# Straight-line passes, nine bursts per head and a later inversion in an attention and feed-forward kernel

## The edit

All loops over passes on the five engines are written out. A head has the bursts 2, 2, 1, 2, 2, 2, 1, 2, 2 in place of 2, 1, 2, 2, 1, 2, 1, 2, 2, 1. The feed-forward lies in 84 visits per pass in place of 72: a sum of the second layer in 7 visits in place of 6, one of the third in 4 in place of 3. The projection moves from the seventh burst of a pass to the fifth. VectorE inverts the sums of a pass's last head in the first four bursts of the next pass, as it does for the other heads, and no longer at the end of the pass.

```diff
-ACT_TURN = 25
...
-PROJECT_AT = 6
-BURSTS = (2, 1, 2, 2, 1) * 2
+PROJECT_AT = 4
+BURSTS = (2, 2, 1, 2, 2, 2, 1, 2, 2)
...
 def visits():
-    weights = [3, 3, 2] * (BURSTS.count(2) * HEADS)
-    counts = [[1, 2] * (FT // 2), [6] * FT, [3] * TT]
+    weights = [1] * (3 * BURSTS.count(2) * HEADS)
+    counts = [[1, 2] * (FT // 2), [7] * FT, [4] * TT]
...
-            for r in range(CB):
-                one_pass(0, r, False)
-            with sp.Fori(1, B - 1) as b:
+            for b in range(B):
                 for r in range(CB):
-                    one_pass(b, r, False)
-            for r in range(CB):
-                one_pass(B - 1, r, r == CB - 1)
+                    one_pass(b, r, b == B - 1 and r == CB - 1)
...
-            for s in range(ACT_TURN):
-                exponentials(0, s)
-            with act.Fori(0, PASSES - 1) as i:
-                for s in range(ACT_TURN, STEPS + ACT_TURN):
+            for i in range(PASSES):
+                for s in range(STEPS):
                     exponentials(i, s)
-            for s in range(ACT_TURN, STEPS):
-                exponentials(PASSES - 1, s)
...
-            with pe.Fori(0, CB) as i:
-                one_pass(i, False)
-            with pe.Fori(CB, PASSES - 1) as i:
-                one_pass(i, True)
-            one_pass(PASSES - 1, True, last=True)
+            for i in range(PASSES):
+                one_pass(i, i >= CB, last=i == PASSES - 1)
...
-            with pool.Fori(0, PASSES) as i:
+            for i in range(PASSES):
                 one_pass(i)
...
-                    if j > 0 and piece < PIECES:
-                        invert(i, j - 1, piece)
+                    if HEADS * i + j > 0 and piece < PIECES:
+                        invert(*((i, j - 1) if j > 0 else (i - 1, HEADS - 1)), piece)
                     if first <= SPLIT_AT < ended and not last:
                         split(i + 1)
-                for piece in range(PIECES):
-                    invert(i, HEADS - 1, piece)
...
-            with dve.Fori(0, CB) as i:
-                one_pass(i, False)
-            with dve.Fori(CB, PASSES - 1) as i:
-                one_pass(i, True)
-            one_pass(PASSES - 1, True, last=True)
+            for i in range(PASSES):
+                one_pass(i, i >= CB, last=i == PASSES - 1)
+            for piece in range(PIECES):
+                invert(PASSES - 1, HEADS - 1, piece)
```

More of the change, by code:

```diff
@@ L802, in one_pass @@
                 i = CB * b + r
-                projects = not (type(b) is int and b == 0)
+                projects = b > 0
                 sp.wait_ge(rest_stored, 16 * i + 16)
```

## The computation

```python
xn = layernorm(x)
q, k, v = (split_heads(xn @ W + b) for W, b in ((Wq, bq), (Wk, bk), (Wv, bv)))
q, k = rope(q), rope(k)
weights = softmax(q @ k.T / sqrt(256))
attn = merge_heads(weights @ v) @ Wo + bo
h = s0 * (concat([xn, -xn]) @ sign(k0));  h = relu(h) * 2
h = s1 * (h @ sign(k1));                  h = relu(h) * 2
out = x + attn + s2 * (h @ sign(k2))
```

## Baseline

| quantity | value |
|---|---|
| time, median of 3 (lowest to highest) | 2853.73 us (2850.63 to 2857.89) |
| the profiled execution: its time, its span | 2849.68 us, 2847.9 us |
| TensorE matmuls busy | 2652.8 us (93% of the span) |
| ScalarE busy | 2097.3 us (74%) |
| VectorE busy | 1088.9 us (38%) |
| GpSimd busy | 374.2 us (13%) |
| exponentials (L881): number, mean, idle before them | 2048, 1034 ns, 536.6 us, of it 535.1 until the scores (L905) |
| TensorE's projection matmuls (L968) waiting for the load of y | 4.5 us in 3 waits |
| inversion of one piece (L1053), mean | 922 ns |
| multiplication of a head by its sums (L1032), mean | 1285 ns |

### Its profile

How to read it: one execution, slowest core, us unless ns; L and a number is a source line. 1 busy time by engine, 2 the same in 40 slices (tenths; PEclk the granted TensorE clock), 3 DMA queues, 4 the chain that set the end, 5 groups by cost and what they waited for, 6 DMA issues and landing times.

```text
span 2847.9 us, 55682 instructions
## 1 busy us (share of the span) xinstructions
PE 2652.8 (93%) x20423; PEld 1323.3 (46%) x20423; DVE 1088.9 (38%) x1689; ACT 2097.3 (74%) x2301; POOL 374.2 (13%) x309
## 2 busy tenths in 40 slices
PE   6777299999999999999999999999999999999997
PEld 3344144444444444444444444444444444454544
DVE  7999532323232323323232323232333333332323
ACT  4445278787878878787878787887877787878783
POOL 5888400000000000000000000000000000000000
PEclk9988699999999999999999999999999999999998
DMA  6666521211121212222222212121122222221213
GB/s 198 192 196 195 152 54 50 57 48 51 44 53 48 68 46 56 63 54 66 57 72 55 67 45 73 47 81 48 50 66 55 60 57 72 57 70 46 74 41 100
DMA packets 279715, 212.13 MB, mean 74 GB/s; under 512 B 183616, under 2 KB 227392, under 8 KB 272960
## 3 DMA queue, kind: packets, MB, share of 16 engines
q1 hardware_dynamic: 271040, 200.30, 26.0%
q10 hardware_dynamic: 8448, 8.39, 0.9%
HBM read 132.08 MB, written 76.55 MB: 73 GB/s over the span
## 4 chain that ended last, share of the span: by engine, by line
PE 78%; issue 6%; DMA 2%; SPq 2%; POOL 0%; ACT 0%; DVE 0%; ACTq 0%; POOLq 0%; DVEq 0%
PE ps_o L920 30%; PE ps_f L955 24%; PE ps_s L905 21%; PE ps_f L968 2%; SPq L798 1%; DMA y<-rest_sum_d 1%; PE ps_f L1013 0%; POOL heads L1032 0%; ACT probs L881 0%; DMA q_rows<-row_shift 0%; DMA rest_sum_d<-rest_sum 0%; DMA probs<-rest_sum_d 0%; DVE sums L1053 0%; SPq L806 0%; DVE k_rows L1129 0%
## 5 line engine op out<-in xcount | busy, mean ns | idle before, releaser
L881 ACT ACTIVATE probs<-ps_s 128x1024 f32<-128x1024 f32 x2048 | 1937.3, 1034 | 536.6 <-PE ps_s L905 535.1
L920 PE MATMUL ps_o<-probs,v_ones 128*32 128x512 f32 x8192 | 1012.6, 601 | 0.0
L905 PE MATMUL ps_s<-q_rows,k_rows 50*128 50x512 f32 x4096 | 871.6, 443 | 63.0 <-DMA q_rows<-row_shift 32.8
L905 PEld LDWEIGHTS ps_s<-q_rows,k_rows 50*128 50x128 f32 x4096 | 369.1, 185 | 764.9 <-ACT probs L881 638.9
L1087 DVE TENSOR_SCALAR h_hi<-ps_f 128x512 fp32r<-128x512 f32 x224 | 154.3, 689 | 1035.4 <-PE ps_f L955 1035.4
L955 PE MATMUL ps_f<-h_hi,ffn_w 64*128 64x512 f32 x2048 | 409.9, 393 | 0.0
L955 PE MATMUL ps_f<-h_lo,ffn_w 64*128 64x512 f32 x2048 | 409.3, 392 | 0.0
L920 PEld LDWEIGHTS ps_o<-probs,v_ones 128*32 128x32 f32 x8192 | 200.9, 109 | 419.3 <-issue 352.4
L1032 POOL TENSOR_TENSOR heads<-heads,sums 128x512 f32<-128x512 f32 x64 | 82.2, 1285 | 2082.2 <-DVE sums L1053 2082.2
L1053 DVE RECIPROCAL sums<-sums 128x128 f32<-128x128 f32 x256 | 225.3, 922 | 2.2
L955 PEld LDWEIGHTS ps_f<-h_lo,ffn_w 64*128 64x128 f32 x2048 | 198.5, 187 | 32.3
(11 more groups left out here) (95 smaller groups left out, 1446.7 us busy)
## 6 DMA issues: line engine op xcount, KB each, us to landing
k_rows<-k_parts SPq DMA_DIRECT2D x128, 256.0 KB
q_rows<-q_parts SPq DMA_DIRECT2D x384, 64.0 KB
q_parts<-parts SPq DMA_DIRECT2D x32, 512.0 KB, 3.7
k_parts<-parts SPq DMA_DIRECT2D x32, 512.0 KB, 4.6
k_rows<-k_parts SPq DMA_DIRECT2D x128, 128.0 KB
x_chunk<-in_x ACTq DMA_DIRECT2D x16, 512.0 KB, 4.2
xn_t<-xnT SPq DMA_DIRECT2D x16, 512.0 KB, 4.5
v_heads<-v_sb SPq DMA_DIRECT2D x16, 512.0 KB, 5.4
```

What stands on the lines that cost most here:

```text
L881: nc.scalar.activation(probs[:, s % PBUF, half * 2 * C:(half + 1) * 2 * C], ps_s[:, half].rearrange("p c n -> p (c n)"), ACT.Exp, scale=SC ...
L905: last = nc.tensor.matmul(ps_s[:, half, w], k_rows[rows, u, t * P:(t + 1) * P], q_rows[rows, u, half], start=True, stop=True)
L920: last = nc.tensor.matmul(ps_o[32 * c:32 * c + 2 * DH], v_ones[:, u, t], probs[:, s % PBUF, c * C:(c + 1) * C], start=(t == 0), stop=(t == ...
```

## Measured

Slower: a run takes 6.8% more time than it did.

| quantity | before | after |
|---|---|---|
| time, median of 4 each (lowest to highest) | 2855.81 us (2850.63 to 2858.66) | 3048.54 us (3045.18 to 3052.79) |
| ratio, 95% interval | | 1.0681 (1.0660 to 1.0702) |
| profiled execution, span | 2847.9 us | 3043.4 us |
| TensorE busy | 2652.8 us (93%) | 2744.5 us (90%) |
| ScalarE idle before exponentials | 536.6 us | 726.7 us |

The change costs 193 us. ScalarE's exponentials take as long as before, and 190 us more lie idle between them, nearly all until new scores from TensorE.

What follows compares the result with a forecast made beforehand. The prediction took ScalarE and TensorE as coupled in the steady part, with a gap at each long burst. 2854 + 64 - 34 + 112 gave 2996 us, stated as 2985 for a possibly sooner reload; range 2885 to 3050.

Steps and rivals of the forecast that it cites:

- One more gap per head: ScalarE's wait for new scores at each long burst: seven per head in place of six, about 1.0 us per head, +64 us.
- What else the bursts do: Feed-forward visits in the bursts: cut from 8 to about 7 parts, they free TensorE, which only waits longer; no term.
- The turn of the loop: Between passes: writing them out removes 2.43 us from last weighing to next scores, at some 14 turns, -34 us.
- The late store: Last head's store, issued at +18.4 not +14.4: TensorE waits some 9 to 10 us in 12 projecting passes, +112 us.

## Looking back

### Why the prediction was right in direction and too small

The prediction gave 2985 us, 131 us over the kernel before; measured were 193 us. The main cause of the loss is the new burst pattern: 155 us, the difference between two kernels with written-out passes and the inversion at the end of the pass, one with the nine bursts (2945.94 us) and one with the ten (2790.78 us). They differ in the visits and in the place of the projection as well; its place alone was not put back, but TensorE's wait for its loads is the shorter one with the nine bursts (7.1 us in all, against 15.5). The late inversion adds 103 us (2945.94 to 3048.54), and the written-out passes give back 66 us (2857.22 to 2790.78).

- **One more gap per head, forecast +64 us: right.** The step was that each long burst leaves ScalarE idle for about 1.1 us, whatever feed-forward lies in it. In kernels with written-out passes a head took 36.32, 37.44 and 38.56 us with six, seven and eight long bursts. The 1.12 us per head, times 64, are 72 us. Fewer bursts did not help, because the count that matters is that of the long ones.
- **What else the bursts do, forecast as nothing: this is the step that failed.** The prediction had the shorter visits "free TensorE, which then only waits longer", and counted no new wait. 83 of the 155 us lie outside the gap. Two waits of TensorE on VectorE came with the pattern. One is 2.11 us at each of 15 pass starts, 31.6 us in all: the last burst of a head is now long, and VectorE's program puts the copy of the head, which waits for the end of the weighing, ahead of sums that were ready. Behind 13 of these 15 waits TensorE's clock was at 1.2 GHz for a while. With VectorE's order turned round alone, the wait was gone and the kernel took 2995.09 us, 53 less; the three first heads of a pass that no projection touches became 3.3 us shorter (41.56 to 38.25), which for 15 passes is an estimate of 50 of the 83 us. (With the inversion put back first, the same edit gave only 6 us, since TensorE then came earlier to the projection and waited there for its loads.) The other wait is 1.3 us in each of 16 passes, 20.8 us in all, where the third layer starts within a burst. With eight long bursts per head and no short one it starts on a burst, and that wait is gone. Some 12 of the 83 us are left, and these are not told apart.
- **The turn of the loop, forecast -34 us: mis-sized.** It was read as the 2.43 us for which TensorE stood idle, at 14 turns. That part was near: the profile of the kernel before has 13 turns of 1.6 to 3.2 us, 29 us in all. Two things were left out. In the loop's body the gaps between exponentials were 1.12 us where straight-line code has 1.05, which is 0.41 us per head or 26 us for 64; and behind seven of the turns the clock was at 1.2 GHz for part of the next microseconds. With the passes alone written out the kernel took 2790.78 us, 66 less. The Trainium skill, "Runtime: NRT & Kernel Launch", section "Instruction fetch mechanics", says that a taken branch to code outside the loaded pages stalls until these are fetched. The idle 2.42 us at the turn, and none in the straight-line passes, agree with that, though no run separates such a stall from the other work of a turn.
- **The late store, forecast +112 us: right mechanism, near in size by some luck.** The step was that the inversion in the first bursts of a pass holds back the store of the last head, and that TensorE then waits at the projection for the loads behind that store in the queue. With the inversion alone put back to the end of the pass, 103 us went. In one pass, counted from the end of the last weighing ahead of it, the store went out at 22.0 us and not at 18.4, and TensorE was at the projection at 23.9 and not at 20, both later by the wait at the pass start: with VectorE's order turned round alone they stood at 18.2 and 20.1. The loads landed at 30.9, inside the 30 to 32 forecast, but only because two errors met, the later store and the way from its issue to the landing, 9 us and not 12 to 14. The wait was 7.7 us in the mean and not 9 to 10, and what the sum did not have is the clock: after the wait the projection took 5.49 us in place of 3.71. The cost also depends on the bursts: with the ten bursts of before, the late inversion adds 52 us (2790.78 to 2842.93), not 103.

The windows of the changed kernel behind the wait at a pass start, and around the start of the projection that follows, show the clock. The columns are the window in us, the busy time and number of instructions of PE, PEld, DVE, ACT and POOL, TensorE's granted clock as a share of 2.4 GHz, the DMA share and GB/s:

```profile
1491.80:1495.10 3.30, 3.30 (x18) 2.16 (x20) 1.77 (x3) 1.76 (x2) 0.00 (x0) 0.50 0.13 52
...
1511.00:1519.00 8.00, 0.96 (x9) 0.45 (x6) 3.44 (x6) 2.18 (x3) 2.76 (x4) 0.79 0.63 209
1519.00:1521.00 2.00, 2.00 (x5) 1.64 (x6) 0.00 (x0) 0.00 (x0) 0.00 (x0) 0.50 0.04 8
```

In the first window, behind 2.11 us of idle time, TensorE works at 1.2 GHz. In the second it is idle for 7 us, and in the third it works at 1.2 GHz again. The Trainium skill, "TensorE: Matmul & The Clock Gate", section "HAM oscillation — how this bites in real kernels", describes this pattern of a wait for a load and slow matmuls behind it; the last two rows agree.

The terms are -66 for the passes, +72 for the gap, +83 for the other costs of the bursts and +103 for the late inversion, 192 us of 193 measured. They close by construction, since the 83 are what the gap leaves of the 155, and they hold for this order of steps: with the late inversion in place, the new bursts cost 206 us (2842.93 to 3048.54).

### What to carry to other kernels

Before merging short bursts into long ones, find what the idle time belongs to: here it belonged to each long burst, so that fewer bursts with more long ones among them were slower. Work moved into the last burst before a hand-over falls behind the hand-over in another engine's program order, and a deferred operation delays everything that an in-order queue holds behind its result. Waits in front of one load do not add up: when one goes, the engine arrives earlier and waits at the next (here turning VectorE's order round gave 53 us alone, and 6 us when the inversion had been put back before it).

### What the hardware showed beyond that

The loop cost more than its turn: with nothing but the passes written out, the gaps between exponentials inside a pass went from about 1.12 to 1.05 us. Which instruction of the loop's body takes the 0.07 us was not tried. At one turn of the loop TensorE stood idle for 2.31 us and soon again for 1.73; in the 9 us from the start of the second stretch it was granted 0.60 (4 us) and 0.64 (5 us) of its clock, which is 1.2 GHz for part of them. The 16 projection matmuls, 3.71 us at full clock, took 5.49 us behind a wait of 7.04 us, at a granted clock of 0.67. Issuing can hold a queue as well: after the change, the four small stores of a pass's third head, which the program puts right behind twelve row loads, took SyncE some 10 to 13 us to issue; those of the fourth head took 1.7 us.
